# Semaphores of a stage cleared in a block of their own after it, instead of inside the next stage

**Profile.** How to read it: one execution, slowest core, us unless ns; L and a number is a source line. 1 busy time by engine, 2 the same in 40 slices (tenths; PEclk the granted TensorE clock), 3 DMA queues, 4 the chain that set the end, 5 groups by cost and what they waited for, 6 DMA issues and landing times. The chain is left out here.

```text
span 3791.6 us, 72570 instructions
## 1 busy us (share of the span) xinstructions
PE 3259.9 (86%) x26666; PEld 2661.1 (70%) x26666; DVE 2312.7 (61%) x4349; ACT 1712.8 (45%) x3102; POOL 779.3 (21%) x635
## 2 busy tenths in 40 slices
PE   5899999997978869989999796899999999734786
PEld 4677777776977659877777685677676777633676
DVE  4566666655656656667776566566666756457464
ACT  1344444444533335444554454566666666300453
POOL 0211111111111101212222111312212212110343
PEclk8999999998988879999999898999999999855798
DMA  4000000001010000010000111000000000300342
GB/s 144 9 6 6 6 6 6 3 5 37 22 25 0 0 24 0 18 46 0 0 0 1 35 22 53 7 0 0 0 0 0 0 0 0 109 6 0 87 111 59
DMA packets 64846, 80.75 MB, mean 21 GB/s; under 512 B 9731, under 2 KB 56707, under 8 KB 64501
## 3 DMA queue, kind: packets, MB, share of 16 engines
q1 hardware_dynamic: 58628, 71.27, 6.2%
q0 software_dynamic: 6144, 8.52, 1.2%
HBM read 66.93 MB, written 12.85 MB: 21 GB/s over the span
## 5 line engine op out<-in xcount | busy, mean ns | idle before, releaser
L1389 POOL TENSOR_TENSOR L0a_prob<-L0a_prob 128x1024 f32<-128x1024 f32 x48 | 117.3, 2443 | 571.0 <-PE L0a_o L1747 571.0
L1491 ACT ACTIVATE L0a_prob<-L0a_st 128x512 f32<-128x512 f32 x256 | 138.7, 596 | 201.2 <-PE L0a_st L1714 174.5
L1395 POOL TENSOR_TENSOR L3a_shift<-L3a_neg,L3a_mx 128x256 fp32r<-128x256 f32 x128 | 95.5, 746 | 556.4 <-DVE L3a_mx L1972 554.4
L1491 ACT ACTIVATE L3a_prob<-L3a_st 128x512 f32<-128x512 f32 x256 | 138.7, 596 | 128.4 <-PE L3a_st L1714 128.4
L1972 DVE TENSOR_REDUCE L0a_mx<-L0a_s 128x2 f32<-128x512 f32 x256 | 164.4, 684 | 39.4 <-PE L0a_s L1690 37.5
L2291 ACT ACTIVATE L2a_prob<-L2a_st 128x512 f32<-128x512 f32 x256 | 132.2, 603 | 117.5 <-PE L2a_st L2331 117.5
L1962 DVE SCALAR_TENSOR_TENSOR L3a_qk_lo<-L3a_raw,cols_sb,L3a_qk_hi 128x256 fp32r<-128x256 f32 x256 | 156.4, 650 | 36.6 <-ACT L3a_qk_hi L1482 36.6
L1972 DVE TENSOR_REDUCE L3a_mx<-L3a_s 128x2 f32<-128x512 f32 x256 | 163.8, 680 | 18.0 <-PE L3a_s L1690 17.9
L2568 DVE TENSOR_REDUCE L2a_mx<-L2a_s 128x2 fp32r<-128x512 f32 x256 | 163.5, 681 | 15.0 <-PE L2a_s L2331 15.0
L1911 DVE RECIPROCAL L0a_rsum<-L0a_sum 128x256 f32<-128x256 f32 x16 | 28.1, 1758 | 197.9 <-PE L0a_sum L1762 176.3
L1911 DVE RECIPROCAL L3a_rsum<-L3a_sum 128x256 f32<-128x256 f32 x16 | 28.1, 1758 | 174.3 <-PE L3a_sum L1762 155.3
(11 more groups left out here) (625 smaller groups left out, 11939.4 us busy)
## 6 DMA issues: line engine op xcount, KB each, us to landing
moe_stage<-in_moe_w SPq DMA_DIRECT2D x16, 1024.0 KB, 16.1
x_sb<-in_x SPq DMA_DIRECT2D x1, 4096.0 KB, 24.0
L0a_gate<-gate_rows SPq DMA_DIRECT2D x32, 128.0 KB, 3.8
L0m_gate<-gate_rows SPq DMA_DIRECT2D x32, 128.0 KB, 3.8
L2a_gates<-gate_rows SPq DMA_DIRECT2D x2, 2048.0 KB, 10.9
L2m_gate<-gate_rows SPq DMA_DIRECT2D x32, 128.0 KB, 3.9
out_x<-x_sb SPq DMA_DIRECT2D x1, 4096.0 KB, 13.8
token_rows<-x_sb SPq DMA_DIRECT2D x1, 4096.0 KB, 26.7
```

The source lines that it names most:

```text
L1389: nc.gpsimd.tensor_tensor(both[:, :, :, 0:N], both[:, :, :, 0:N], both[:, :, :, N:2 * N], ALU.add).then_inc(halves_done, 1)
L1395: nc.gpsimd.tensor_tensor(shift[:, u % 4, :, :, :], neg64[:].unsqueeze(1).unsqueeze(1).to_broadcast([P, 2, TT, 64]), mx[:, u % 2, :, :].un ...
L1491: A(prob[:, u % 4, h, :], st_ps[u % 2][h][:], ACT.Exp, scale=64 ** -0.5).then_inc(p_done, 1)
```

**Timings so far.**

| what | before |
|---|---|
| median of 3 runs | 3793.63 us (3793.43 to 3797.69) |
| profiled execution, its time | 3793.43 us |
| profiled execution, its span | 3791.6 us |
| mean granted clock of TensorE | 0.924 |
| TensorE matmul busy (PE) | 3259.9 us, 86% |
| VectorE busy (DVE) | 2312.7 us, 61% |
| ScalarE busy (ACT) | 1712.8 us, 45% |
| GpSimd busy (POOL) | 779.3 us, 21% |

**Reference program.**

```python
x = _L0_cond_ref(x, cond_1024[:, None, :], ...)          # attention, 16 heads of 64, and MLP, modulated
x = _L1_cond_ref(x, cond_1024, ...)                      # attention, one head of 256, and MLP, FiLM
x = _L2_cond_ref(x, cond_1024, mask_BxS_bk0, ...)        # masked attention, 16 heads of 16, and MLP
x = _L3_cond_ref(x, cond_1024[:, None, :], ...)          # attention, 16 heads of 64, q/k norm, then experts
return x
```

**Change tried.** The list of used semaphores, the extra lifetime and `clear_used` go. When a stage's block is over, one more block follows in which GpSimd clears all semaphores of that stage, and only then are they given back, so that the next stage is handed the same ones again. The `clear_used(sp, g)` call at the end of SyncE's stream goes from every stage, and so does the small block after the last one.

```diff
 @contextmanager
-def semaphores(nc, g, prefix):
-
-    ctx, made = ExitStack(), []
-
-    def sem(name):
-        made.append(ctx.enter_context(nc.semaphore(f"{prefix}_{name}")))
-        return made[-1]
-
-    yield sem
-    g["used_ctx"].close()
-    g["used"], g["used_ctx"] = made, ctx
-
-
-def clear_used(engine, g):
-    for s in g["used"]:
-        engine.sem_clear(s)
+def semaphores(nc, prefix):
+
+    with ExitStack() as ctx:
+        made = []
+
+        def sem(name):
+            made.append(ctx.enter_context(nc.semaphore(f"{prefix}_{name}")))
+            return made[-1]
+
+        yield sem
+        with nc.Block() as block:
+            @block.gpsimd
+            def _(pool):
+                for s in made:
+                    pool.sem_clear(s)
...
@@ the same in all ten stages
-    with semaphores(nc, g, "c") as sem, ExitStack() as ctx:
+    with semaphores(nc, "c") as sem, ExitStack() as ctx:
...
             sp.wait_ge(x_in, 16)
-            clear_used(sp, g)
...
@@ program
         experts(nc, t, g, out, moe)
-        with nc.Block() as block:
-            @block.sync
-            def _(sp):
-                clear_used(sp, g)
-        g["used_ctx"].close()
```

More of the change, by code:

```diff
@@ L407, in attention @@
     cols = g["cols"]
-    with semaphores(nc, g, nm) as sem, ExitStack() as ctx:
+    with semaphores(nc, nm) as sem, ExitStack() as ctx:
         sb = lambda n, s, d=F32: ctx.enter_context(nc.sbuf_tensor(f"{nm}_{n}", s, d))
@@ L2915, in route @@
 def route(nc, t, g, out, moe):
-    with semaphores(nc, g, "r") as sem, ExitStack() as ctx:
+    with semaphores(nc, "r") as sem, ExitStack() as ctx:
         sb = lambda n, s, d=F32: ctx.enter_context(nc.sbuf_tensor(f"r_{n}", s, d))
@@ L3411, in program @@
              "head_sel": sb("head_sel_sb", [P, 95]), "fold": sb("fold_sb", [P, 16]), "pair_sel": sb("pair_sel_sb", [P, 62]), "mhalf": sb("mhalf", [P, 8]),
-             "idx": sb("idx_sb", [P, E, SC], U32),
-             "used": [], "used_ctx": ExitStack()}
+             "idx": sb("idx_sb", [P, E, SC], U32)}
         x_in, set_up = sem("x_in"), sem("set_up")
```

**Predicted.** TensorE bounds the stages, but the change acts at their borders, where all engines stand still and the last engine's added instructions are time. 3793.6 + 5 (barriers) + 20 (clears) = 3819 us, range 3806 to 3843.

**After the run.** Change in run time: +0.75%.

| | before | after |
|---|---|---|
| median of 4 runs | 3793.53 us (3792.99 to 3797.69) | 3822.1 us (3820.34 to 3825.77) |
| ratio to before | | 1.0075, 95% interval 1.0056 to 1.0092 |
| profiled execution, its time | 3793.43 us | 3824.63 us |
| span | 3791.6 us | 3822.8 us |
| PE / DVE / ACT / POOL busy | 3259.9 / 2312.7 / 1712.8 / 779.3 us | 3262.8 / 2309.6 / 1712.0 / 780.7 us |

The change made the kernel 28.6 us slower. By the interval of the ratio the increase lies between 21 and 35 us. No engine is busy for longer in any way that matters.

A forecast was written before the change was run, and what follows sets the result against it.

The forecast's parts named there:

- Moving the clears off SyncE saves nothing: Inside the next stage: SyncE clears long before that stage ends, then waits for TensorE, so removing them gains no time.
- 363 clears at the borders, the last block unchanged: After nine of ten stages GpSimd makes 363 clears while others wait; the tenth block keeps 33 as before.
- The barrier of a block: At each of nine new blocks: a cheap barrier, 0.54 us by the L2a to L2m gap, 5 us in all.
- A clear: At the nine new borders: 0.055 us per GpSimd clear, between bounds 0.03 and 0.145 us, 20 us for 363.
- The strongest way to no change: At the borders: barrier crossed during code fetch, clears say 0.01 us; nine blocks 4 to 7 us, about 3799 us; same 0.05.

**Why the prediction was right: clears in series at the borders, though two terms were mis-sized.**

**The main cause.** In the changed kernel nine new blocks hold every engine for 28.2 us in sum, while GpSimd alone issues 363 semaphore clears, one by one, about 0.07 us apart; the measured time rose by 28.6 us, from 3793.53 to 3822.1 us (21 to 35 us by its interval). With nine such blocks left empty, and the clears where they had been, the blocks took 2.7 us in sum and the kernel 3799.97 us against 3794.48 us, so the clears are 28.2 - 2.7 = 25.5 us, 0.070 us each. Clearing twice at the borders brought the kernel to 3850.19 us, 28 us more for 396 more clears. Clearing whole ranges of numbers with one instruction, in the same blocks, brought it back to 3799.28 us.

**Moving the clears off SyncE saves nothing: right.** The argument was that SyncE waits at every barrier for engines that come later. It named 38.0 us as the wait at the end of the routing stage; that row (line 3165) is the end of the experts, and the routing stage's wait (line 2919) was 149.3 us. Neither was the tightest place, as the end of L2m shows below. With every semaphore cleared twice inside the next stage's SyncE stream, 396 clears more, the kernel took 3795.75 us against 3795.12 us. The Trainium skill says in "Trainium Architecture — The Big Picture", under "Inside one NeuronCore", that each engine has its own instruction stream and that they meet only through semaphores. The trace agrees: SyncE's clears don't show in any other engine's time as long as SyncE isn't the last at the barrier; in the kernel before, the smallest lead that it had at the end of a stage in whose stream it had cleared was 11.8 us, in L2m (through at 2308.0, barrier open at 2319.8).

**363 clears at the borders, the last block unchanged: right.** The trace counts 396 clears, 33 of them in the last block, and the tail after the last store was 10.5 us before and after.

**The barrier of a block, forecast 5 us for nine: too large by the waits.** It was taken from the 0.54 us between the last addition of one stage and the first copy of the next. That gap holds more than a barrier: the end of an engine's work, the barrier, and the start of new work. An added block that does nothing shows only the middle part as a wait, 0.3 us, 2.7 us for nine. The time of the kernel with empty blocks can't tell the two sizes apart: it rose by 5 us, interval 1.5 to 9 us.

**A clear, forecast 0.055 us, 20 us for 363: too small.** It was measured at 0.070 us, 25.5 us for 363. The forecast was picked between two bounds, and both were poor. The lower one, 0.03 us, was the distance between GpSimd's first memory fills, another instruction. The upper one, 0.145 us, came from the tail, with 4.32 us assumed for the last store to be over. (Its own numbers give slightly more: 3791.6 - 3781.05 - 4.32 is 6.2 us, less two barriers 5.1 us, 0.156 us a clear.) In the trace of the kernel before the sequencers' instructions at the end of the last stage (line 3165), and the clears of the last block (line 69), say how the tail is really made up:

```profile
L3165 POOLq DRAIN  x1: 5280/5280/5280, 3783.5 to 3783.5; - x1
L3165 SPq EVENT_SEMAPHORE  x1: 17/17/17, 3789.0 to 3789.0; - x1
...
L69 SPq EVENT_SEMAPHORE_RANGE_CLEAR  x33: 25/30/36, 3789.0 to 3791.3; - x33
```

GpSimd comes to its drain at 3783.5, 2.4 us after the record of its last store, and drains for 5.28 us; the barrier opens at 3789.0, so 2.6 us are left for the 33 clears and the last barrier. Those 33 clears start over 2.3 us, 0.072 us apart. Inside the stages of the same kernel SyncE's clears stood somewhat closer together, 0.057 us apart for L0a's 61 and 0.063 us for L3a's 73:

```profile
L69 SPq EVENT_SEMAPHORE_RANGE_CLEAR  x61: 25/30/30, 1073.9 to 1077.3; - x61
...
L69 SPq EVENT_SEMAPHORE_RANGE_CLEAR  x73: 25/30/42, 3357.4 to 3361.9; - x73
```

So the trace of the kernel before held the price in the sequencer's own records, between 0.057 and 0.072 us: 21 to 26 us for 363 clears, and with 2.7 us of barriers 23 to 29 us, against 28.6 us measured. GpSimd in the changed kernel was at the upper end, with 61 clears over 4.2 us and 73 over 5.4 us, 0.070 and 0.075 us each. The Trainium skill gives in "Runtime: NRT & Kernel Launch", under "The ~15µs preamble/postamble breakdown", 51 semaphores per engine reset in about 1.5 us, an estimate of 0.029 us a semaphore. The trace doesn't agree for the clears of this kernel, at 0.057 to 0.075 us each.

**The sum.** 25 us were forecast and 28.6 us measured; the barriers were 2 us too dear and the clears 5 to 6 us too cheap, and part of the one error hid the other, which is luck. The range, 3806 to 3843 us, didn't come out of the two bounds of a clear either: with the forecast barriers they give 3810 and 3852 us.

**The strongest way to no change didn't occur.** It wanted clears of 0.01 us or less, hidden behind the fetch of the next code. They started 0.07 us apart, seven times that, and every engine's sequencer waited for the last one.

**What to carry to other kernels.**

Housekeeping costs nothing in the stream of an engine that has slack before the next barrier, and its full serial time at a border where all engines wait: here 396 additional clears cost 28 us in one place and 0.6 us, at most 4.6 us by its interval, in the other. If such work has to stand at a border, make it few instructions (one clear over a range of semaphore numbers) or deal it out to the engines; the border's own barrier is the small part. For the price of an instruction that no busy row counts, look up the sequencer's records of its line in the trace before, rather than bounding it from gaps around it, and expect it to differ with place and engine: here 0.057 to 0.075 us on SyncE and GpSimd.

**What the runs showed of the hardware that was not expected.**

- A clear's record is 0.044 us long on GpSimd and 0.030 us on SyncE, but the clears start 0.070 to 0.075 us apart on GpSimd (61 over 4.2 us, 73 over 5.4 us) and 0.057 to 0.072 us apart on SyncE (61 over 3.4 us, 33 over 2.3 us): the recorded duration of an instruction on the queue isn't its price; the distance of the starts is.
- One clear over 61 semaphores took 0.367 us, 61 single ones 4.2 us.
- A barrier whose engines are all there already took 0.3 us, 2.7 us for nine; GpSimd's drain after the last indirect store took 5.28 us.
- Four engines clearing side by side didn't wait for one another: 73 clears took 1.5 us instead of 5.4 us, and the kernel 3802.22 us against 3822.1 us with one.
